# Gathering the transposes and scans of each block into one run on TensorE

**Profiler page.** The page is one execution under the profiler, slowest core; times in us unless marked ns, Lnnn a source line. Parts: engine busy times, 40 slices in busy tenths (PEclk is TensorE's granted clock), DMA queues, the critical chain, the costliest instruction groups (busy, mean ns, idle before and its releaser), DMA issues.

```text
span 1700.8 us, 33316 instructions
## 1 busy us (share of the span) xinstructions
PE 1659.1 (98%) x8672; PEld 1309.0 (77%) x8672; DVE 1328.8 (78%) x2040; ACT 1010.9 (59%) x1985; POOL 536.7 (32%) x460
## 2 busy tenths in 40 slices
PE   7798999999999999999999999999999999899998
PEld 6687777777777777777777787778777777688876
DVE  6987898788878887888788879887898788863245
ACT  5455777477647764776477547755775577432221
POOL 2554443144314421442244224422442244210000
PEclk9999999999999999999999999999999999999999
DMA  4125554055405541554155314531553154012100
GB/s 161 57 98 165 134 131 118 17 130 136 114 16 132 130 111 26 127 132 104 32 133 127 98 38 131 134 86 46 130 130 84 49 134 123 26 44 74 31 25 37
DMA packets 175551, 159.58 MB, mean 94 GB/s; under 512 B 68896, under 2 KB 151072, under 8 KB 175392
## 3 DMA queue, kind: packets, MB, share of 16 engines
q1 hardware_dynamic: 175520, 159.22, 35.3%
HBM read 150.23 MB, written 8.91 MB: 94 GB/s over the span
## 4 chain that ended last, share of the span: by engine, by line
PE 81%; DVE 7%; issue 5%; ACT 4%; POOL 1%; DMA 1%; DVEq 0%; ACTq 0%; SPq 0%; POOLq 0%
PE ip L1015 46%; PE ip L1162 17%; PE yp L1112 9%; PE ip L1219 3%; PE tr L1090 3%; DVE xc L701 2%; PE yp L1015 1%; DVE m_sb L797 1%; ACT sq L563 1%; DVE work L707 1%; DVE yt_lo L810 1%; ACT df L514 1%; PE yp L1155 1%; ACT yt_hi L522 1%; ACT xc L441 1%
## 5 line engine op out<-in xcount | busy, mean ns | idle before, releaser
L1015 PE MATMUL ip<-x_hi,w_hi 128*128 128x512 f32 x1264 | 519.2, 411 | 4.6 <-DVE xc L701 2.9
L1015 PE MATMUL ip<-x_hi,w_lo 128*128 128x512 f32 x1264 | 500.6, 396 | 0.0
L1015 PE MATMUL ip<-x_lo,w_hi 128*128 128x512 f32 x1264 | 500.2, 396 | 0.0
L701 DVE SCALAR_TENSOR_TENSOR xc<-ip,prm,xc 128x510 f32<-128x510 f32 (+2 forms) x432 | 317.5, 744 | 27.7 <-ACT xc L441 10.7
L512 ACT ACTIVATE df<-cum_i,neg_cum_j 128x256 f32<-128x256 f32 x512 | 240.8, 470 | 125.9 <-DVE m_sb L797 113.7
L797 DVE SCALAR_TENSOR_TENSOR m_sb<-df,g_sb 128x384 f32<-128x384 f32 x512 | 270.7, 550 | 31.8 <-ACT df L514 24.7
L1015 PEld LDWEIGHTS ip<-x_hi,w_hi 128*128 128x128 f32 x1264 | 238.2, 188 | 65.3 <-issue 12.6
L1015 PEld LDWEIGHTS ip<-x_hi,w_lo 128*128 128x128 f32 x1264 | 238.5, 189 | 57.9
L1015 PEld LDWEIGHTS ip<-x_lo,w_hi 128*128 128x128 f32 x1264 | 238.9, 189 | 49.1
L381 POOL TENSOR_TENSOR work<-work 128x512 f32 (+1 forms) x128 | 188.0, 1488 | 203.7 <-DVE work L804 203.7
L317 POOL TENSOR_TENSOR w_lo<-w_raw,w_hi 128x1024 fp32r<-128x1024 f32 x71 | 157.9, 2225 | 244.6 <-ACT w_hi L423 243.6
(11 more groups left out here) (113 smaller groups left out, 2086.8 us busy)
## 6 DMA issues: line engine op xcount, KB each, us to landing
w_raw<-in_pack SPq DMA_DIRECT2D x64, 514.5 KB, 3.5
wo_raw<-out_pack SPq DMA_DIRECT2D x64, 257.0 KB, 2.7
cum_i<-cum_scratch SPq DMA_DIRECT2D x128, 128.0 KB, 2.3
cum_i<-cum_scratch SPq DMA_DIRECT2D x128, 112.0 KB, 2.3
cum_i<-cum_scratch SPq DMA_DIRECT2D x128, 96.0 KB, 2.2
cum_i<-cum_scratch SPq DMA_DIRECT2D x128, 80.0 KB, 2.1
cum_i<-cum_scratch SPq DMA_DIRECT2D x128, 64.0 KB, 2.3
g_scratch<-work SPq DMA_DIRECT2D x8, 768.0 KB, 3.6
```

The lines of the kernel that those rows point to most:

```text
L701: dve.scalar_tensor_tensor(o[:, :, s:], i[:, :, :L - s], prm[:, par, col + 3 - s:col + 4 - s], o[:, :, s:], ALU.mult, ALU.add).then_inc(co ...
L1015: last = pe.matmul(bank, r(w[:, par, at:at + P]), r(x[:, c, q * HALF:(q + 1) * HALF]), start=(n == 0), stop=(n == 3 * KC - 1))
```

**Timings so far.**

| | before |
|---|---|
| time, median of 3 runs | 1702.34 us (1702.33 to 1705.19) |
| the profiled execution's own time | 1702.58 us |
| its span in the profile | 1700.8 us |
| mean granted TensorE clock | 0.995 of full speed |
| PE (TensorE matmul) busy | 1659.1 us, 98% |
| DVE (VectorE) busy | 1328.8 us, 78% |
| ACT (ScalarE) busy | 1010.9 us, 59% |
| POOL (GpSimd) busy | 536.7 us, 32% |
| PE on the chain that ended last | 81% |
| the transposes' group (line 1090), 512 matmuls | 272 ns each (median) |
| the scans' group (line 1112), 2048 matmuls | 181.0 us busy, 329 ns each |
| the scaled copy (line 767), 128 of them | 680 ns each (median) |

**Task.**

```python
zxbcdt = hidden_states @ in_proj_w.T
gate, xBC, dt = ...                       # 8192, 8192 + 2 * 8 * 128, 128 columns
xBC = silu(causal_conv(xBC, conv_w, 4 taps) + conv_b)
x, B, C = ...
dt = softplus(dt + dt_bias); xs = x * dt
G = einsum('bcihn,bcjhn->bhcij', C, B)
y = einsum('bhcij,bcjhd->bcihd', G * exp(segment_sum(A * dt)), xs) + carried state   # over all chunks
y = (y + D * x) * silu(gate)
y = y * rsqrt(mean_over_group(y * y) + eps) * norm_w
x = layernorm(hidden_states + y @ out_proj_w.T)
return layernorm(x + (x @ gate_w.T * (x @ up_w.T)) @ down_w.T)
```

**Change tried.** On TensorE the transposes of the second half (`turn(k, 1)`) move from the end of the block before to the place between units 1 and the scans, and the transposes of the next block's first half come directly behind the scans, ahead of unit 2. So each block has the transposes of half 1, four scans and the transposes of half 0 in one run, and units 2, 3, 0, 1 in another. On VectorE the scaled copy of the second half, `x_times_dt(k, 1)`, moves from between the first two scores to between the second and third x tap of the first half, and `x_silu(k + 1, 0)` comes one tap earlier.

```diff
--- before.py
+++ after.py
@@ -812,17 +812,18 @@
 
             def one(k, par, g, ahead=True, last=False):
                 nxt = 1 - par
-                score(k, 2, 0)
+                for b in (2, 3):
+                    for h in range(2):
+                        score(k, b, h)
+                if ahead:
+                    x_tap(k + 1, 0, 1, nxt)
+                    x_tap(k + 1, 0, 2, nxt)
                 x_times_dt(k, 1, par)
-                score(k, 2, 1)
-                score(k, 3, 0)
-                score(k, 3, 1)
                 if ahead:
-                    for s in range(1, TAPS):
-                        x_tap(k + 1, 0, s, nxt)
+                    x_tap(k + 1, 0, 3, nxt)
                     x_tap(k + 1, 1, 1, nxt)
+                    x_silu(k + 1, 0, nxt)
                     x_tap(k + 1, 1, 2, nxt)
-                    x_silu(k + 1, 0, nxt)
                     x_tap(k + 1, 1, 3, nxt)
                 if last:
                     rest(g, 0)
@@ -1098,7 +1099,6 @@
                     last = pe.transpose(tr[:, q, t * P:(t + 1) * P], dt_e[:, (4 * q + t) * P:(4 * q + t + 1) * P], ident[:, :])
                 last.then_inc(tr_done, 1)
             turn(0, 0, 0)
-            turn(0, 1, 0)
 
             def scan(k, b, par):
                 q, o = b // 2, (b % 2) * L
@@ -1120,13 +1120,14 @@
                     pe.wait_ge(out_free, g * TT + (j + 1))
                     if ahead:
                         unit(k + 10, par, j)
+                turn(k, 1, par)
                 pe.wait_ge(ms_done, g * TT + 1)
                 for b in range(BATCH):
                     scan(k, b, par)
                 if ahead:
-                    for q in range(2):
-                        unit(k + 10, par, 2 + q)
-                        turn(k + 1, q, 1 - par)
+                    turn(k + 1, 0, 1 - par)
+                    unit(k + 10, par, 2)
+                    unit(k + 10, par, 3)
 
             def turn_normed(t):
                 pe.wait_ge(normed, t + 1)
```

**Estimate beforehand.** TensorE was taken to bound each block at about 15 us; +22 us for the stall and -13 us for the edges gave about +9 us, 1711 us, range 1694 to 1726 us.

**Outcome.** The kernel now needs 1.5% more time.

| | before | after |
|---|---|---|
| time, median | 1703.49 us (1702.33 to 1705.19, 4 runs) | 1728.57 us (1728.28 to 1729.71, 4 runs) |
| ratio after / before | | 1.0148, interval 1.013 to 1.0165 |
| span of the profiled execution | 1700.8 us | 1726.6 us |
| granted TensorE clock | 0.995 | 0.995 |
| PE / DVE / ACT busy | 98% / 78% / 59% | 96% / 77% / 58% |

The change costs 25 us. The work is the same: 33316 instructions in both, PE busy 1659.1 and 1661.5 us. What grew is waiting. These lines of the page of before, and then of after, are the ones that moved; the last column is the engine's idle time ahead of the group and what ended most of it.

The account below looks back on a forecast made before the run.

Parts of the forecast that it names:

- TensorE bounds the block: Inside a block TensorE's rows follow one another without idle time, about 15 us a block, 64 blocks.
- The new dependence: Second half's transposes to silu to next block's first transposes: silu ends about 722.8, wanted at 722.5; stall 0.3 to 0.4 us a block.
- the term of 22 us: TensorE's stall for the silu over all blocks, 19 to 26 us, entered in the sum as +22.
- Joining the runs: TensorE's transposes beside the scans: two edges of 0.08 us, perhaps 0.05 to 0.1 at scan entry; 10 to 16 us gained.
- The scaled copy ends in time for the third scan: On VectorE the second half's copy ends at about 720.7, before the third scan wants it.
- Strongest way to the other side: Silu ends 0.3 us earlier, or the joined run hides more: no stall, 1690 us; chance of faster 0.30.

**Why the prediction was right in direction and far too small.**

The main cause of the 25 us: the change lets two chains outgrow TensorE's own 15.03 us a block, and the longer of them is a loop of VectorE and ScalarE of 15.39 us (the other is the one forecast, through the silu to TensorE's transposes). It runs from the convolution taps on VectorE through the silus, the skip terms and the scores to ScalarE's decays and the gate's tanh, and back through the last scores to the next taps. TensorE is not on it. Before, it took 14.95 us, and 15.15 twice in a group of eight blocks, 15.03 on average, so that it only just kept up with TensorE. The scaled copy of the second half stood where VectorE waited for ScalarE in any case; between two taps it stands where ScalarE waits for VectorE. That move alone, in the kernel before, lengthened the loop to 15.25 us and the kernel to 1715.7 us. With the silu one tap earlier as well, VectorE's new order on TensorE's old one gave 15.39 us and 1722.0 us, 17 of the 25 us (the kernel before took 1704.4 and 1704.8 us beside these two). The silu's part is 0.13 us: in its new place VectorE comes to it before ScalarE's tanh has ended, and waits. What is left of the 25 us comes of TensorE's new order: VectorE's order alone left TensorE its 15.03 us for the first two or three blocks of each group, and in the kernel after these take 15.34 to 15.40 us too, since TensorE there waits for the silu from the first block on.

Point by point:

- *TensorE bounds the block, and what else happens is judged by whether it stalls TensorE.* True before, at 98% busy. It hid that another loop stood 0.08 us below it in most blocks. This is the step that failed first: no step of the prediction added up that loop, and it put VectorE's new order at nothing but what it did to one silu. The Trainium skill, page "Perfetto Trace Analysis", section "Identifying the Most-Contended Engine", names the engine with the highest occupancy as the one to optimise first, and for TensorE goes by its weight loads and the share of its peak arithmetic instead of its matmuls' busy time. This trace does not bear that out for a change of order: by the matmuls the one at 96% waits and the one at 77% sets the pace, and by the weight loads, at 76%, the two can't be told apart.
- *The new dependence, second half's transposes, copy, third tap, tanh, silu, first half's transposes, stalls TensorE by 0.3 to 0.4 us a block.* The chain exists and has this size: with one later tap left out, so that the loop no longer leads, the blocks took 15.33 us and the kernel 1723.4 us, and 15.01 us and 1701.9 us with the wait for the silu removed too, so 0.32 us a block. But in the kernel as it is, this is not what binds: with that wait alone removed the blocks took 15.41 us and the kernel 1725.5 us. What a block of after stands above TensorE's own pace is 15.39 - 15.01 = 0.38 us, about 23 us over 61 blocks. So the term of 22 us was right in size by luck, since its cause was the second of two. (Its chain has two small slips: the tanh follows the third tap 0.04 us behind, not 0.13, and the terms add up to 722.06 us for the silu's start, not 722.15.)
- *Joining the runs saves two edges and an entry, 0.16 to 0.25 us a block, 13 us in all.* This is the term that was mis-sized. With both limits lifted it shows as 15.03 - 15.01 = 0.02 us a block, 1 us in all. The rows of before, and then those of the kernel with both waits gone, say why:

```profile
719.08 0.39 PE L1015 MATMUL ip<-x_hi,w_lo 128*128 128x512 f32 x1
719.40 2.82 PE L1112 MATMUL yp<-m_sb,xs 128*64 128x256 f32 x32
722.15 0.50 PE L1015 MATMUL ip<-x_hi,w_hi 128*128 128x512 f32 x1
722.48 0.40 PE L1015 MATMUL ip<-x_lo,w_hi 128*128 128x512 f32 x1
```

```profile
781.83 0.39 PE L1015 MATMUL ip<-x_hi,w_lo 128*128 128x512 f32 x1
782.06 0.60 PE L1092 MATMUL tr<-ident,work 128*128 128x128 f32 x4
782.59 2.82 PE L1112 MATMUL yp<-m_sb,xs 128*64 128x256 f32 x32
785.35 0.65 PE L1092 MATMUL tr<-ident,x_hi 128*128 128x128 f32 x4
785.75 0.48 PE L1015 MATMUL ip<-x_hi,w_hi 128*128 128x512 f32 x1
786.07 0.40 PE L1015 MATMUL ip<-x_lo,w_hi 128*128 128x512 f32 x1
```

Two projection matmuls in a row start 0.23 to 0.24 us apart. Before, the scans took 719.08 to 722.48 less two such distances, 2.93 us, and each run of transposes between units 0.43 us: 3.79 us together. The joined run takes 781.83 to 786.07 less two such distances, 3.77 us. The two edges to the projections are gone, but the scans start 0.53 us behind the first transposes, where a projection matmul starts 0.36 us behind them, and the weight loads of the second transposes wait 0.17 us behind the scans. So the extra 0.08 us of one row was taken for a price of a boundary that disappears; it moved. The Trainium skill, page "TensorE: Matmul & The Clock Gate", section "Part 2: What happens when you issue a matmul", says that weight loads are pulled ahead of matmuls in flight, under conditions that it names. The trace of after agrees for the transposes behind a unit, whose loads started at 744.68, while a projection matmul ran, ahead of their matmuls at 744.91, and shows 0.17 us of idle loads ahead of the scans in spite of it.
- *The scaled copy ends in time for the third scan.* In the steady state of after, yes. In the first block and the last two it did not, since the taps ahead of it were late: TensorE waited 2.61, 2.13 and 3.23 us there. The first two of these stand behind the 4.5 us (1.6 and 2.9) that the first block and the last but one lost. The prediction put this at nothing.
- *Strongest way to the other side, 1690 us with no stall.* Even with both waits gone TensorE's order gave 1701.9 us (1704.4 us for the kernel before beside it), with 4.1 us in it that the first block lost to the late copy.

So +22 for the stall and -13 for the edges should have been +23 and -1, with +4.5 for the first block and the last but one: 26.5, less the 0.6 us outside the blocks, against 25.8 us between the two traces and 25.1 between the medians.

Left open: why VectorE stood idle for 3.78 us with nothing to wait for that the profile shows, where it leaves its loop for the last two blocks. It made the copy late there. All five kernels that have the copy in its new place and all taps show a pause of 3.3 to 3.9 us ahead of this score; with the copy in its old place it is 1.1 and 1.5 us, and with one tap less 0.5 us. The kernel with one tap less has a distance of 9.53 us in this place, near the 9.42 of before.

```profile
1459.80 1.02 DVE L797 SCALAR_TENSOR_TENSOR m_sb<-df,g_sb 128x384 f32<-128x384 f32 x2 [3.78 <-issue]
```

**What to carry to other kernels.**

Before an instruction is moved on an engine that is not the bottleneck, find the loop that this engine closes with its partners from one iteration to the next, and compare its length with the bottleneck's: here 14.95 against 15.03 us in most blocks, so that there was nothing to spend. A slot in which the engine waits for its partner is nearly free (0.17 of the copy's 0.60 us here), one in which the partner waits for it costs most of the instruction (0.48 us), and the idle time that a profile shows (77% busy) does not say which of the two a slot is. When removing a wait moves the stall to another place and leaves the period the same to 0.02 us, it is not the wait that sets the time, and the next thing to look for is an engine whose own rows repeat with that period.

**What the runs showed of the hardware that was not expected.**

- A VectorE tap of 0.74 us that needs the one ahead of it starts 0.78 us behind it, after 0.04 us of idle time; independent instructions of 0.68 to 0.74 us start 0.60 to 0.66 us apart. So another instruction between two dependent taps gives back 0.12 us. The 0.73 us that the prediction took for a tap is the mean of both kinds. The Trainium skill, page "VectorE: DVE Perf Modes", section "The DRAIN you can't avoid", has it that the next operation does not start until the pipe is empty, and that one which is not held starts earlier; the 0.60 and 0.66 us, less than the instructions' own 0.68 and 0.74, agree with the second half of that.
- From the start of four transposes on TensorE to the start of the VectorE copy that waited for them lay 0.73 to 0.75 us in every case in after (8 of 8), where their row lasts 0.60 us.
- In the same two blocks of each of the first seven groups, in all nine kernels, VectorE started its next score 0.80 us (in one block 0.89) behind the gate instead of 0.60. The code's loop over pairs of blocks jumps back at these places, but the loop of the last group shows nothing of it, so the cause is open. The extra 0.2 us lengthened VectorE's loop where no wait stood behind it (14.94 to 15.15 us in before) and vanished where one did (0.68 to 0.48 us of waiting in after).
- A slower loop behind a faster one does not show at once: with VectorE's order alone, TensorE kept its 15.03 us for two to three blocks of each group before it slowed to 15.4 us.
